# Packing a gathered node list into 16 groups of 112 places in place of 17

**Profiler page.** How to read it: one execution, slowest core, us unless ns; L and a number is a source line. 1 busy time by engine, 2 the same in 40 slices (tenths; PEclk the granted TensorE clock), 3 DMA queues, 4 the chain that set the end, 5 groups by cost and what they waited for, 6 DMA issues and landing times.

```text
span 241.8 us, 5683 instructions; the slowest of 8 cores (232.1 to 241.8 us)
## 1 busy us (share of the span) xinstructions
PE 192.5 (80%) x2076; PEld 154.2 (64%) x2076; DVE 194.5 (80%) x536; ACT 162.8 (67%) x311; POOL 142.0 (59%) x155
## 2 busy tenths in 40 slices
PE   0956794989788779999996887759698787999960
PEld 0413493767677667888885776637587675888640
DVE  3469699868689999789999889758989887676780
ACT  2038877799226956789988687757578768888310
POOL 7007834689854897386889847738756876201010
PEclk9985779799999999999999999999889999999965
DMA  5999999999999997889999999999998996200001
GB/s 146 313 323 319 321 330 322 327 314 305 286 291 347 323 308 227 266 266 257 302 279 280 298 261 300 281 270 288 264 258 276 269 268 235 100 0 4 0 18 43
DMA packets 8769, 59.75 MB, mean 247 GB/s; under 512 B 1932, under 2 KB 2189, under 8 KB 4106
## 3 DMA queue, kind: packets, MB, share of 16 engines
q0 software_dynamic: 6256, 42.18, 57.9%
q1 hardware_dynamic: 2482, 17.18, 22.3%
HBM read 67.20 MB, written 0.33 MB: 279 GB/s over the span
## 4 chain that ended last, share of the span: by engine, by line
DMA 33%; PE 33%; DVE 16%; issue 10%; POOL 2%; SPq 1%; ACT 1%; POOLq 0%; DVEq 0%; ACTq 0%
DMA raw<-adj_rows,half_index 24%; PE psum L460 12%; DMA ring<-at_own 10%; PE psum L444 6%; PE psum L369 6%; PE psum L358 4%; DVE junk L774 4%; PE psum L468 3%; DVE masked_own L695 3%; DVE row_hot L724 2%; DVE stats L678 2%; PE psum L525 1%; POOL x_all L997 1%; DVE moment L670 1%; SPq L326 1%
## 5 line engine op out<-in xcount | busy, mean ns | idle before, releaser
L594 ACT ACTIVATE masked<-psum,minus_one 125x448 fp8e4<-125x448 f32 x170 | 101.6, 634 | 30.5 <-PE psum L444 26.3
L460 PE MATMUL psum<-first,masked 125*128 125x257 f16 x680 | 105.1, 277 | 3.2 <-ACT masked L594 3.2
L774 DVE SCALAR_TENSOR_TENSOR junk<-raw 112x1250 fp8e4<-112x1250 f32 x68 | 101.4, 1500 | 5.5 <-DMA raw<-adj_rows,half_index 5.4
L444 PE MATMUL psum<-moving,raw 128*128 128x112 bf16 (+1 forms) x680 | 61.9, 214 | 18.2 <-issue 11.2
L444 PEld LDWEIGHTS psum<-moving,raw 128*128 128x128 bf16 (+1 forms) x680 | 49.8, 101 | 29.0 <-issue 13.5
L460 PEld LDWEIGHTS psum<-first,masked 125*128 125x128 fp8e4 x680 | 59.4, 99 | 9.2 <-ACT masked L594 3.8
L988 POOL DMA_INDIRECT raw<-adj_rows,half_index x34 | 45.6, 1340 | 17.2 <-issue 7.2
L1016 POOL TENSOR_TENSOR second<-wide,second 112x128 f16<-112x128 f32 x17 | 12.5, 736 | 40.7 <-ACT second L610 37.1
L369 PE MATMUL psum<-first,masked_own 125*128 125x128 f16 (+1 forms) x400 | 31.9, 236 | 1.4 <-POOL first L961 1.4
L369 PEld LDWEIGHTS psum<-first,masked_own 125*128 125x128 fp8e4 x400 | 27.5, 106 | 6.4 <-issue 3.6
L358 PE MATMUL psum<-raw 96*128 96x512 bf16 (+1 forms) x80 | 20.5, 347 | 10.6 <-DVE masked_own L695 10.4
(11 more groups left out here) (134 smaller groups left out, 210.1 us busy)
## 6 DMA issues: line engine op xcount, KB each, us to landing
ring<-at_own SPq DMA_DIRECT2D x5, 1562.5 KB, 34.7
raw<-at_own SPq DMA_DIRECT2D x2, 1562.5 KB, 28.3
x_all<-x_nodes SPq DMA_DIRECT2D x4, 640.0 KB, 19.3
at_keep<-at_own SPq DMA_DIRECT2D x1, 1562.5 KB, 12.4
raw<-y_t SPq DMA_DIRECT2D x1, 625.0 KB, 5.6
raw<-adj_rows,half_index POOLq DMA_INDIRECT x34
x<-h_own SPq DMA_DIRECT2D x1, 320.0 KB, 39.5
ring<-y_nodes SPq DMA_DIRECT2D x1, 320.0 KB
```

The source lines that it names most:

```text
L444: last = nc.tensor.matmul(bank_of("group", n)[0:m, b * G:(b + 1) * G], raw16[:, g % SLOTS, j * ROWS:j * ROWS + m], moving[:, g % 2, :], st ...
L460: last = nc.tensor.matmul(sum_ps[g % 2][:, 0:SUM], masked[0:ROWS, n % MASKED, b * G:b * G + P], first[0:ROWS, j, :], start=j == 0, stop=j ...
L594: nc.scalar.activation(masked[0:ROWS, n % MASKED, 0:GROUP], bank_of("group", n)[0:ROWS, 0:GROUP], ACT.Relu, bias=minus_one[0:ROWS], satura ...
L774: nc.vector.scalar_tensor_tensor(out=junk[0:G, k % 2 * PART:(k % 2 + 1) * PART], in0=entries, scalar=1.0, in1=entries, op0=ALU.is_equal, o ...
```

**Starting point.**

| what | value |
|---|---|
| time, median of 3 runs | 246.04 us (244.85 to 248.82) |
| the profiled execution's own time | 243.54 us |
| span of its slowest core (core 0) | 241.8 us (all cores: 232.1 to 241.8) |
| busy in that span: PE (TensorE), DVE (VectorE), ACT (ScalarE), POOL (GpSimd) | 80%, 80%, 67%, 59% |
| moved by the core's DMA engines | 59.75 MB, 42.18 MB of them by the gathers' queue |
| chain that ended last, by engine | DMA 33%, PE 33%, DVE 16%, issue 10% |

**Task.**

```python
h = jnp.maximum(_layernorm(x, axis=-1), 0.0)
x = x + _L0_gnn_ref(h, adj, L0_gnn_h0, L0_gnn_y)
#   L0: adj = A * (y @ y.T); divided by its row sums; 0.9 * (adj @ input) + 0.1 * h0
h = jnp.maximum(_layernorm(x, axis=-1), 0.0)
x = x + _L1_gnn_ref(h, adj, L1_gnn_weight, L1_gnn_bias)
#   L1: relu(concatenate([x, adj @ x]) @ weight + bias)
```

**Change tried.** Places are numbered through both parts. Part 0 fills only 4 groups; a node of tiles 5 to 14 whose place is beyond them is taken up by the list of part 1, whose matmuls and one-hot columns now cover all 35 tiles and compare with column numbers 4 to 15. The numbering of part 1 includes the counts of part 0's tiles. The numbering of part 1 now stands on TensorE ahead of group 0, the list of part 1 in group 0 (after step 8) in place of group 1 (after step 2). VectorE makes the one-hots of part 1 ahead of two of group 0's checks and finishes the list right behind them, where it did so in group 1. The final check compares all places with one bound.

```diff
-    PARTS = ((OWN_TILES, 15, 5), (15, TILES, 12))
+    PARTS = ((OWN_TILES, 15, 4), (15, TILES, 12))
...
 (place_part)
-                                            start=True, stop=hi - lo == 1)
-                    for t in range(cols.start, cols.stop - 1):
-                        later = cols.stop - 1 - t
-                        last = nc.tensor.matmul(pos_ps[0:ROWS, t + 1:cols.stop], ones16[0:ROWS, 0:ROWS],
+                                            start=True, stop=False)
+                    for t in range(cols.stop - 1):
+                        later = cols.stop - max(t + 1, cols.start)
+                        last = nc.tensor.matmul(pos_ps[0:ROWS, cols.stop - later:cols.stop], ones16[0:ROWS, 0:ROWS],
...
 (list_part)
-                    for t in range(lo - OWN_TILES, hi - OWN_TILES):
+                    for t in range(hi - OWN_TILES):
...
+                place_part(1)
+
                 def turn_moving(g):
...
                     add_up(n)
-                    if g == 0 and q == 4:
-                        place_part(1)
-                    if g == 1 and q == 2:
+                    if g == 0 and q == 8:
                         list_part(1)
...
 (hot_part)
-                    nc.vector.tensor_tensor(column[0:ROWS, cols, 0:n], a.unsqueeze(2).to_broadcast([ROWS, width, n]),
-                                            columns_g[0:ROWS, 0:n].unsqueeze(1).to_broadcast([ROWS, width, n]), ALU.is_equal)
+                    at = sum(m for _, _, m in PARTS[:k])
+                    so_far = slice(0, cols.stop)
+                    nc.vector.tensor_tensor(column[0:ROWS, so_far, 0:n],
+                                            place[0:ROWS, 1, so_far].unsqueeze(2).to_broadcast([ROWS, cols.stop, n]),
+                                            columns_g[0:ROWS, at:at + n].unsqueeze(1).to_broadcast([ROWS, cols.stop, n]), ALU.is_equal)
...
-                        nc.vector.tensor_tensor(column_hot[0:ROWS, cols, i, 0:n], column[0:ROWS, cols, 0:n],
-                                                value[0:ROWS, i, cols].unsqueeze(2).to_broadcast([ROWS, width, n]), ALU.mult)
+                        nc.vector.tensor_tensor(column_hot[0:ROWS, so_far, i, 0:n], column[0:ROWS, so_far, 0:n],
+                                                value[0:ROWS, i, so_far].unsqueeze(2).to_broadcast([ROWS, cols.stop, n]), ALU.mult)
...
                 invert(slice(0, OWN_TILES), own_inverted)
+                hot_part(1)
                 check(0, 2)
                 check(0, 3)
-                hot_part(1)
+                finish_list(1)
                 for g in range(1, LISTED - 2):
...
-                    if g == 1:
-                        finish_list(1)
```

More of the change, by code:

```diff
@@ L393, in list_part @@
                     pe.wait_ge(hot_ready, k + 1)
-                    for t in range(lo - OWN_TILES, hi - OWN_TILES):
+                    for t in range(hi - OWN_TILES):
                         last = nc.tensor.matmul(list_ps[0:G, at:at + 2 * n], row_hot[0:ROWS, t, :],
                                                 column_hot[0:ROWS, t, :, 0:n],
-                                                start=t == lo - OWN_TILES, stop=t == hi - OWN_TILES - 1)
+                                                start=t == 0, stop=t == hi - OWN_TILES - 1)
                     last.then_inc(gathered_list, 1)
@@ L826, in check_own @@
                     link(nc.vector.memset(bad[0:ROWS, 3:4], 0.0))
[L828 to L831, removed]
+                    link(nc.vector.scalar_tensor_tensor(out=place[0:ROWS, 0, :], in0=place[0:ROWS, 1, :], scalar=LISTED - 0.5,
+                                                        in1=need[0:ROWS, :], op0=ALU.is_gt, op1=ALU.mult))
                     link(nc.vector.reduce_sum(bad[0:ROWS, 4:5], place[0:ROWS, 0, :], AX.X))
```

**Predicted.** Gathers bound the kernel up to about 205 us, then the groups still to be computed. A tail 7.2 us shorter but starting about 2 us later gives 5 us gained: 240.6 us, range 237.5 to 244.0 us.

**Outcome.** Run time went down by 3.6%.

The changed kernel took 235.13 us (median of 5 runs, 233.52 to 237.5), beside 244.88 us for the kernel before in the same rounds: ratio 0.964, 95% interval 0.9591 to 0.9689, or 8.8 us at 244.88 us. Forecast were 240.6 us and a range of 237.5 to 244.0; it is faster than that. Some executions of any of these kernels run in a second, slower state, and the ratios, their intervals and the times given for the run with group 4 emptied leave those out.

The account below looks back on a forecast made before the run.

Parts of the forecast that it names:

- one group of steps less at the tail: After the last gather lands: one whole group fewer to compute, 7.2 us of TensorE and ScalarE work saved.
- the tail was to begin 2.2 us later: At the landing that starts the tail: fuller group 4 delays it, filled idle time offsets part; about 2 us later.
- a dip in DMA use: DMA share 0.67 and 0.86 over 92 to 107 us: 3.4 us of idle transfer time to be filled.
- The 5.6 us: Gathers behind group 4: 68 of its 112 places get filled, so the landing comes up to 5.6 us later.
- The earlier list: Part 1's list, last line at 92.46 us before: coming earlier, it helps the fuller group fill 3.4 us idle.
- the additional work ahead of group 0: At the start: ten more small matmuls, ranks drawn ahead, wider one-hots; about 2 us, not reaching the end.
- The overflow of the list: A core listing over 1792 nodes runs the general path, above 570 us; slower by over 2% had chance 0.07.

**Why the prediction was right about the group and wrong about the size.**

**The main cause, forecast rightly: one group of steps less at the tail.** After the transfers have ended, TensorE works through the groups that are left without a pause, 7.2 us each. With the packed list kept and an empty 17th group put back, the kernel took 0.9922 of the time before in place of 0.964. The difference is 6.9 us (about 2 us either way) of the 8.8 us won; 7.2 us was forecast.

**The step that failed: the tail was to begin 2.2 us later.** The sum had 7.2 us for the group, less 5.6 us because group 4 is filled up and every later gather stands behind more rows, plus 3.4 us because that closes a dip in DMA use. The 5.6 us were worked out as bytes over the core's 288 GB/s. The number of empty places behind them was near (68 taken, where 0.39 of the nodes would give 72; 63 on the mean of the cores), but the delay did not come. On the medians of the cores the last half of group 14 was turned to at 201.5 us before and 200.6 us after; and with the group put back, so that packing and order alone are left, the kernel was 1.9 us (0.5 to 3.3) faster than before and not 2.2 us slower. That difference of 4 us is the miss: about 5 us were forecast and 8.8 came. Of the 1.9 us, the earlier list with its order alone brought 1.5 us and the packing 0.4 us, which is nothing within its error of about 2 us.

**What stands in its place.** A gather is complete when the last of 16 DMA engines has landed, and the rows of a partly filled group do not lie evenly with them. The 33 to 65 rows of group 4 all lay in the first partitions; with 53 and with 33 rows eight engines landed early together, at 96.1 to 96.6 us, and the others up to 102.3 us. So the fullest engines, it follows, carried nearly a full group already, and the 47 to 79 rows that the packing added went mostly to engines that had room. The records don't name the engines; this is inferred from when they land. Between two kernels of 17 groups that differ by the packing alone, the middle engine landed group 10 3.1 us later (154.3 to 157.4 us) and the last one 0.4 us later (160.3 to 160.7 us). Three runs bear this out. Filling group 4 cost nothing to within about 2 us (ratio 0.9939 with the order alone, 0.9922 with the packing too). Emptying it in the changed kernel, so that 112 nodes are left out, gained 6.3 us (232.59 to 226.31 us), so its rows are not free; by bytes over 288 GB/s, less the idle time that opens, it would have been 2.9 us. And in the kernel before, dealing its rows out over the engines, with not one byte less, gained 1.0% (0.9896, 0.9836 to 0.9957). A coarser dealing, in interleaved runs of 28 partitions, gained nothing that can be measured (0.9974, 0.9925 to 1.0023); by the map of partitions to engines in the Trainium skill, DMA: Bandwidth & Descriptors, section "The descriptor swizzle", it leaves an engine with all 8 of its rows. The intervals of the two dealings overlap a little, and the finer one touches the last two groups as well, so the load of the fullest engine is the account that fits all of these runs, not one that a single run proves.

**The earlier list** was counted among what fills the dip. That failed: alone, it gave a ratio of 0.9939 (0.9882 to 0.9996), 1.5 us, while the dip stayed (mean DMA share of the cores over 92 to 107 us 0.86 before, 0.80 with the earlier list alone, 0.95 with the packed list). So its 1.5 us, if they are real, do not come from the dip; where they come from stays open.

**Forecast rightly as well:** the additional work ahead of group 0 (2.12 us of small matmuls) starts the groups later, 71.1 us and not 68.8 us on the medians, and this is nearly made up by group 8, which begins at 142.5 us and not 142.0. The overflow of the list, named as the strongest way to a slower kernel, did not happen, but it was near: the fullest core lists 1783 nodes, of 1792 places (its trace has 3662 packets of 10,000 bytes, two a row, 48 of these rows being the unlisted ones that the first three groups read).

**What to carry to other kernels.**

Empty steps behind the last transfer cost their whole time (6.9 us here), so count what a stage still has to do once its data have ended. A gather's wait is over when its slowest engine has landed. Where such a wait bounds the kernel, price rows by what they add to the fullest engine, not by bytes over the core's bandwidth: here the rows that filled a partly filled transfer up cost nothing that could be measured, and all 112 together cost 6.3 us. A partly filled gather was better dealt over the engines (1.0%, 0.4 to 1.6) than packed into the first partitions.

**What the runs showed of the hardware.**

- Landings of one gather lie far apart in a stream that saturates: first to last engine 2.2 us for a group without rows, 10.8 us for 33 to 65 rows, 7.3 us for 112 (group 4, medians over the cores; the changed kernel with group 4 emptied, the kernel before with the earlier list alone, and the packed list with 17 groups), and up to 17 us by group 11. On the cores with all 16 records four engines are ahead in full groups (0.9 to 13.0 us before the fifth, in groups 5, 8, 11 and 14 of five executions). The last 16 partitions of a gather are read only in the first three groups, and by the map of the Trainium skill, DMA: Bandwidth & Descriptors, section "The descriptor swizzle", they belong to four engines, which then have 4 rows and not 8; the landings agree (98.8, 98.8, 98.9 and 98.9 us, the others from 102.5 us, in group 4 of core 0 after the change).
- A skipped place still goes through the queue, cheaply: the change removed 368 packets of the gathers' queue (6256 to 5888) and almost no bytes. The 4-byte packets in the records took 10 ns each on the mean, beside 513 ns for a half row of 10,000 bytes (core 0 of the kernel before).
